# The S4D kernels of an embedding layer: operands with the batch innermost, and complex products as three instructions over both parts

### Which function is being tuned?

```python
def _L0_tok_ref(log_dt, inv_A_real, A_imag, B_ri, C_ri, L):   # L = 256, C_ri = x
    dt = jnp.exp(log_dt)
    A = -jnp.exp(inv_A_real) + 1j * A_imag
    B = B_ri[..., 0] + 1j * B_ri[..., 1]
    C = C_ri[..., 0] + 1j * C_ri[..., 1]
    dtA = A * dt[:, None]
    dA = (1.0 + dtA / 2) / (1.0 - dtA / 2)
    C_term = C * B[None]
    log_dA = jnp.log(dA)
    V = jnp.exp(log_dA[:, :, None] * jnp.arange(L))
    K = 2.0 * jnp.einsum('chn,hnl->chl', C_term, V).real
    return K.astype(jnp.float32)

h = _L0_tok_ref(L0_tok_log_dt, L0_tok_inv_A_real, L0_tok_A_imag, L0_tok_B_ri, x, 256)
h = jnp.concatenate([h, _L0_txt_ref(x_txt, L0_txt_W, L0_txt_b)], axis=1)
h = h + _L0_attn_ref(_layernorm(h, axis=-1), L0_attn_w_qkv, L0_attn_w_out, L0_attn_b_out)
h = h + _L0_ffn_ref(_layernorm(h, axis=-1), ...)
```

### Which lines change?

The scaled inputs `CB`, the input `xT_` and the coefficients `CC` now have the batch c as the innermost dimension (`CB` is r h c, `CC` is r h a c), and the real and imaginary parts of each lie in one tile with a dimension r. The powers are kept as `PR` (real part) and `PI` (imaginary part twice, with a minus sign and without). A complex product is three instructions over both parts: `u * fr`, `u` with its parts exchanged `* fi`, and the sum; before it was four products and two sums, each over one part. `CB` holds its imaginary part negated, so the copy for a = 0 needs no sign and is one instruction. Each squaring step writes the imaginary part twice. The scaled inputs are made in two halves of 64 channels, the second ahead of chunk 2. The tiles from which the kernels are stored moved out of the arena, and `kern_d` has a ahead of c. The layout of `x` is arranged on the host.

```diff
         qk_d = nc.dram_tensor("qk_d", (2, 2, 3, DH * NH, T), bf16, kind="Internal").ap()
-        kern_d = nc.dram_tensor("kern_d", (2, NB, LA, P, LB), f32, kind="Internal").ap()
+        kern_d = nc.dram_tensor("kern_d", (2, LA, NB, P, LB), f32, kind="Internal").ap()
...
         with nc.sbuf_tensor("ssm_arena", [P, 32512], f32) as arena:
-            xT_ = take(2 * NB * P, "p (r c h) -> p r c h", r=2, c=NB)
-            CB = [take(NB * P, "p (c h) -> p c h", c=NB) for _ in range(2)]
-            PW = take(9 * 2 * P, "p (k r h) -> p k r h", k=9, r=2)
-            VV = [[take(HC * LB, "p (h b) -> p h b", h=HC) for _ in range(2)] for _ in range(2)]
-            CC = [[take(HC * NB * LA, "p (h c a) -> p h c a", h=HC, c=NB) for _ in range(2)] for _ in range(2)]
-            TM = [take(HC * LB // 2, "p (h b) -> p h b", h=HC) for _ in range(4)]
-            KS = [take(512, "p (h b) -> p h b", h=8) for _ in range(3)]
-            KS.append(hid[:, :, :].rearrange("p e t -> p (e t)")[:, 0:512].rearrange("p (h b) -> p h b", h=8))
+            xT_ = take(2 * P * NB, "p (r h c) -> p r h c", r=2, h=P)
+            CB = take(2 * P * NB, "p (r h c) -> p r h c", r=2, h=P)
+            PR = take(9 * P, "p (k h) -> p k h", k=9)
+            PI = take(9 * 2 * P, "p (k r h) -> p k r h", k=9, r=2)
+            VV = [take(2 * HC * LB, "p (r h b) -> p r h b", r=2, h=HC) for _ in range(2)]
+            CC = [take(2 * HC * LA * NB, "p (r h a c) -> p r h a c", r=2, h=HC, a=LA) for _ in range(2)]
+            TM = [take(HC * LB, "p (n) -> p n") for _ in range(2)]
+            KS = [a[:, :, :].rearrange("p e t -> p (e t)")[:, 0:512].rearrange("p (h b) -> p h b", h=8)
+                  for a in (xnT, attnT, xn2T, hid)]
             assert at[0] <= 32512
...
         Bi = prm[:, 3 * P:5 * P].rearrange("p (r h) -> p r h", r=2)
+        Bs = xn[:, :, :].rearrange("p t d -> p (t d)")[:, 0:3 * P].rearrange("p (r h) -> p r h", r=3)
         zt = xn2[:, :, :].rearrange("p t d -> p (t d)")
...
             act.wait_ge(kern_ev, u + 1)
-            dst = kern_d[:, :, :, 8 * u:8 * u + 8, :].rearrange("s c a h b -> (s c a) h b")
+            dst = kern_d[:, :, :, 8 * u:8 * u + 8, :].rearrange("s a c h b -> (s a c) h b")
             act.dma_start(dst, KS[u % 4]).then_inc(kern_st[u % 4], 16)
...
             sp.dma_start(Bi, B_ri).then_inc(s_par, 16)
-            for c in range(0, NB, NB // 2):
-                sp.dma_start(xT_[:, :, c:c + NB // 2, :], x[:, :, c:c + NB // 2, :]).then_inc(s_x, 16)
+            for c in range(0, P, P // 2):
+                sp.dma_start(xT_[:, :, c:c + P // 2, :], x[:, :, c:c + P // 2, :]).then_inc(s_x, 16)
             sp.dma_start(ids[:], x_txt).then_inc(s_ids, 16)
...
                     sp.dma_start(gbuf[b % 2][:, s, :].rearrange("p (a b) -> p a b", a=LA),
-                                 kern_d[s, b, :, :, :].rearrange("a h b -> h a b")).then_inc(rows_in[b % 2], 16)
+                                 kern_d[s, :, b, :, :].rearrange("a h b -> h a b")).then_inc(rows_in[b % 2], 16)
...
             sp.wait_ge(tails, 16 * NE)
+            sp.wait_ge(home_scat, 16 * SLOTS * NB)
...
             for q in range(NCH):
-                act.wait_ge(cb_done, 2)
+                act.wait_ge(cb_done, q // 2 + 1)
                 if q >= 2:
 
                     act.wait_ge(kern_full, 4 * (q - 1))
-                for r, sign in ((0, 1.0), (1, -1.0)):
-                    S.activation(CC[q % 2][r][:, :, :, 0],
-                                 CB[r][:, :, q * HC:(q + 1) * HC].rearrange("p c h -> p h c"),
-                                 ACT.Copy, scale=sign).then_inc(chunk_a0, 1)
+                S.copy(CC[q % 2][:, :, :, 0, :], CB[:, :, q * HC:(q + 1) * HC, :]).then_inc(chunk_a0, 1)
...
         def _(dve):
-            TM0 = [t.rearrange("p h b -> p (h b)")[:, 0:P] for t in TM]
+            TM0 = [TM[0][:, n * P:n * P + P] for n in range(2)]
             pre = Steps(dve, pre_dve, 10**6)
             pre.start((None, 0))
 
-            def cmul(step, re, im, ur, ui, fr, fi, tmp, neg=False):
-
-                step.add(V.tensor_tensor(tmp[0], ur, fr, ALU.mult))
-                step.add(V.tensor_tensor(tmp[1], ui, fi, ALU.mult))
-                step.add(V.tensor_tensor(tmp[2], ur, fi, ALU.mult))
-                step(V.tensor_tensor(tmp[3], ui, fr, ALU.mult))
-                step.add(V.tensor_tensor(re, tmp[0], tmp[1], ALU.subtract))
-                if neg:
-                    step(V.scalar_tensor_tensor(im, tmp[2], -1.0, tmp[3], ALU.mult, ALU.subtract))
-                else:
-                    step(V.tensor_tensor(im, tmp[2], tmp[3], ALU.add))
+            def cmul(step, res, u, fr, fi, shape):
+
+                n = math.prod(shape)
+                one, two = (t[:, 0:n].rearrange("p (r h w) -> p r h w", r=2, h=shape[1]) for t in TM)
+                step.add(V.tensor_tensor(one, u, fr, ALU.mult))
+                step(V.tensor_tensor(two, u[:, ::-1, :, :], fi, ALU.mult))
+                step(V.tensor_tensor(res, one, two, ALU.add))
...
             pre(V.reciprocal(t2, t2))
-            pre.add(V.tensor_tensor(PW[:, 0, 0, :], t3, t2, ALU.mult))
-            pre.add(V.scalar_tensor_tensor(PW[:, 0, 1, :], zi, 2.0, t2, ALU.mult, ALU.mult))
-            pre(V.tensor_scalar(Bi, Bi, 2.0, None, ALU.mult))
+            pre.add(V.tensor_tensor(PR[:, 0, :], t3, t2, ALU.mult))
+            pre.add(V.scalar_tensor_tensor(PI[:, 0, 1, :], zi, 2.0, t2, ALU.mult, ALU.mult))
+            pre.add(V.tensor_scalar(Bs[:, 0, :], Bi[:, 0, :], 2.0, None, ALU.mult))
+            pre.add(V.tensor_scalar(Bs[:, 1, :], Bi[:, 0, :], -2.0, None, ALU.mult))
+            pre(V.tensor_scalar(Bs[:, 2, :], Bi[:, 1, :], -2.0, None, ALU.mult))
+
+            def plus(k):
+
+                return PI[:, k, int(k < 6), :]
+
+            def minus(k):
+
+                return PI[:, k, int(k >= 6), :]
+
             for k in range(7):
-                a, c = PW[:, k, 0, :], PW[:, k, 1, :]
+                a, c = PR[:, k, :], plus(k)
                 pre.add(V.tensor_tensor(TM0[0], a, a, ALU.mult))
                 pre.add(V.tensor_tensor(TM0[1], c, c, ALU.mult))
-                pre(V.scalar_tensor_tensor(PW[:, k + 1, 1, :], a, 2.0, c, ALU.mult, ALU.mult))
-                pre(V.tensor_tensor(PW[:, k + 1, 0, :], TM0[0], TM0[1], ALU.subtract))
-            cmul(pre, PW[:, 8, 0, :], PW[:, 8, 1, :], PW[:, 6, 0, :], PW[:, 6, 1, :],
-                 PW[:, 7, 0, :], PW[:, 7, 1, :], TM0)
-
-            dve.wait_ge(s_x, 16 * 2)
-            for g in range(2):
-                cs_ = slice(8 * g, 8 * g + 8)
-                br, bi = (Bi[:, r, :].unsqueeze(1).to_broadcast([P, 8, P]) for r in range(2))
-                tmp = [t.rearrange("p h b -> p (h b)").rearrange("p (c h) -> p c h", c=8) for t in TM]
-                cmul(pre, CB[0][:, cs_, :], CB[1][:, cs_, :], xT_[:, 0, cs_, :], xT_[:, 1, cs_, :], br, bi, tmp)
+                pre.add(V.scalar_tensor_tensor(minus(k + 1), a, -2.0, c, ALU.mult, ALU.mult))
+                pre(V.scalar_tensor_tensor(plus(k + 1), a, 2.0, c, ALU.mult, ALU.mult))
+                pre(V.tensor_tensor(PR[:, k + 1, :], TM0[0], TM0[1], ALU.subtract))
+            t4 = [TM[1][:, n * P:n * P + P] for n in range(4)]
+            pre.add(V.tensor_tensor(t4[0], PR[:, 6, :], PR[:, 7, :], ALU.mult))
+            pre.add(V.tensor_tensor(t4[1], plus(6), plus(7), ALU.mult))
+            pre.add(V.tensor_tensor(t4[2], PR[:, 6, :], plus(7), ALU.mult))
+            pre(V.tensor_tensor(t4[3], plus(6), PR[:, 7, :], ALU.mult))
+            pre.add(V.tensor_tensor(PR[:, 8, :], t4[0], t4[1], ALU.subtract))
+            pre.add(V.tensor_tensor(plus(8), t4[2], t4[3], ALU.add))
+            pre(V.scalar_tensor_tensor(minus(8), t4[2], -1.0, t4[3], ALU.mult, ALU.subtract))
+
+            def scaled_inputs(g):
+
+                dve.wait_ge(s_x, 16 * 2)
+                hs = slice(P // 2 * g, P // 2 * g + P // 2)
+                sh = [P, 2, P // 2, NB]
+                cmul(pre, CB[:, :, hs, :], xT_[:, :, hs, :], Bs[:, 0:2, hs].unsqueeze(3).to_broadcast(sh),
+                     Bs[:, 2, hs].unsqueeze(1).unsqueeze(3).to_broadcast(sh), sh[1:])
                 dve.sem_inc(cb_done, 1)
 
             ck = Steps(dve, chunk_dve, 10**6)
             ck.start((None, 0))
             for q in range(NCH):
                 hp = slice(q * HC, (q + 1) * HC)
-                vr, vi = VV[q % 2]
-                cr, ci = CC[q % 2]
+                vv, cc = VV[q % 2], CC[q % 2]
+                if q % 2 == 0:
+                    scaled_inputs(q // 2)
                 if q >= 2:
 
                     dve.wait_ge(kern_full, 4 * (q - 1))
-                ck.add(V.memset(vr[:, :, 0:1], 1.0))
-                ck.add(V.memset(vi[:, :, 0:1], 0.0))
-                ck.add(V.tensor_copy(vr[:, :, 1], PW[:, 0, 0, hp]))
-                ck(V.tensor_copy(vi[:, :, 1], PW[:, 0, 1, hp]))
+                ck.add(V.memset(vv[:, 0, :, 0:1], 1.0))
+                ck.add(V.memset(vv[:, 1, :, 0:1], 0.0))
```

(28 more changed lines are left out.)

### What does the profiler show before the change?

The page is one execution under the profiler, slowest core; times in us unless marked ns, Lnnn a source line. Parts: engine busy times, 40 slices in busy tenths (PEclk is TensorE's granted clock), DMA queues, the critical chain, the costliest instruction groups (busy, mean ns, idle before and its releaser), DMA issues. The chain is left out here.

```text
span 1630.6 us, 24585 instructions
## 1 busy us (share of the span) xinstructions
PE 1128.8 (69%) x7074; PEld 646.5 (40%) x7075; DVE 1086.3 (67%) x3056; ACT 652.1 (40%) x1551; POOL 440.8 (27%) x416
## 2 busy tenths in 40 slices
PE   0222226788898898898898898898948418888850
PEld 0222212334444444444444444444424316666630
DVE  8999537678778778778778677777723304444447
ACT  1010021455555555555555555555525003333320
POOL 0000021114133234233233232332122304444430
PEclk9966667899999999999999999999979659999985
DMA  5000132234343443343463342442372293444459
GB/s 206 20 33 27 39 88 70 77 84 70 94 92 60 104 91 63 97 93 60 101 86 70 86 97 61 88 88 61 60 171 30 57 218 117 126 122 126 129 168 374
DMA packets 129173, 159.13 MB, mean 98 GB/s; under 512 B 54528, under 2 KB 105728, under 8 KB 127488
## 3 DMA queue, kind: packets, MB, share of 16 engines
q1 hardware_dynamic: 91600, 98.00, 22.5%
q0 software_dynamic: 15552, 35.72, 11.3%
q10 hardware_dynamic: 21920, 24.17, 5.5%
HBM read 92.13 MB, written 67.62 MB: 98 GB/s over the span
## 5 line engine op out<-in xcount | busy, mean ns | idle before, releaser
L1108 DVE TENSOR_REDUCE mx<-bank 128x1 f32<-128x384 f32 x768 | 409.1, 552 | 225.0 <-PE bank L1329 216.1
L739 ACT ACTIVATE EX<-bank 128x384 f32<-128x384 f32 x768 | 371.0, 493 | 403.0 <-PE bank L1342 381.8
L1329 PE MATMUL bank<-KO,QO 96*128 96x384 bf16 x768 | 262.8, 345 | 73.3 <-DVE mx L1108 37.7
L1342 PE MATMUL bank<-QO,KO 99*128 99x384 bf16 x768 | 258.2, 338 | 35.8 <-ACT EX L739 32.7
L1353 PE MATMUL bank<-EX,VP 128*32 128x384 f32 x1536 | 171.8, 520 | 0.8 <-ACT EX L739 0.8
L614 POOL DMA_INDIRECT home_d<-homes,pos x96 | 93.4, 973 | 270.7 <-DVE pos L1064 246.3
L1329 PEld LDWEIGHTS bank<-KO,QO 96*128 96x128 bf16 x768 | 77.0, 100 | 196.9 <-DVE mx L1108 86.8
L652 POOL DMA_INDIRECT y_d<-moe_arena,xm x112 | 108.9, 972 | 161.0 <-DVE moe_arena L1184 108.8
L1413 PE MATMUL bank<-moe_arena 128*128 x448 | 120.3, 392 | 40.2 <-issue 34.4
L594 POOL TENSOR_TENSOR R<-RC 128x768 f32<-128x768 f32 x32 | 47.0, 1469 | 369.7 <-DVE RC L974 369.7
L1174 DVE SCALAR_TENSOR_TENSOR moe_arena<-moe_arena,bank 128x128 f32<-128x128 f32 x112 | 32.2, 288 | 171.9 <-ACT moe_arena L796 171.0
(11 more groups left out here) (181 smaller groups left out, 1916.8 us busy)
## 6 DMA issues: line engine op xcount, KB each, us to landing
qk_d<-TQ SPq DMA_DIRECT2D x64, 288.0 KB, 2.8
moe_arena<-x_d SPq DMA_DIRECT2D x112, 128.0 KB, 2.2
QO<-qk_d SPq DMA_DIRECT2D x64, 192.0 KB
KO<-qk_d SPq DMA_DIRECT2D x64, 192.0 KB
moe_arena<-y_d SPq DMA_DIRECT2D x12, 1024.0 KB, 7.6
QO<-qk_d SPq DMA_DIRECT2D x64, 96.0 KB
KO<-qk_d SPq DMA_DIRECT2D x64, 96.0 KB
h_d<-h ACTq DMA_DIRECT2D x16, 384.0 KB
```

Of the source, the lines that this page charges most:

```text
L739: S.activation(EX[:, i % EXN, :], PB[(UNITS * n + i) % 2][:, 0:T], ACT.Exp).then_inc(exp_done, 1)
L1108: V.tensor_reduce(mx[:, t, h:h + 1], PA[(UNITS * b + i) % 3][:, 0:T], AX.X, ALU.max, negate=True)\
L1329: PE.matmul(PA[w % 3][:, 0:T], QO[b % 2][0:OPS, h, t * P:(t + 1) * P], KO[b % 2][0:OPS, h, :], start=True, stop=True).then_inc(a_full, 1)
L1342: PE.matmul(PB[w % 2][:, 0:T], KO[b % 2][0:OPS + 3, h, t * P:(t + 1) * P], QO[b % 2][0:OPS + 3, h, :], start=True, stop=True).then_inc(b_f ...
```

### How long did it take before?

| | before |
|---|---|
| median of 3 runs | 1641.85 us (1637.04 to 1643.51) |
| the profiled execution, its own time | 1632.44 us |
| its span | 1630.6 us |
| PE busy in the span | 1128.8 us (69%) |
| DVE (VectorE) busy | 1086.3 us (67%) |
| ACT (ScalarE) busy | 652.1 us (40%) |
| POOL (GpSimd) busy | 440.8 us (27%) |
| DVE busy, 0 to 160 us | 151.06 us |
| PE busy, 0 to 160 us | 27.93 us |

### What did the forecast say?

Until about 173 us only VectorE was taken to bound the kernel. Four chunks at 7.7 us save 31 us, squaring and the rest lose 2 us, net 29 us: 1613 us, range 1603 to 1623.

### Did it help?

Run time went down by 1.6%.

| | before | after |
|---|---|---|
| median | 1641.18 us (1637.04 to 1643.51, 4 runs) | 1616.12 us (1613.83 to 1617.70, 4 runs) |
| the profiled execution, its own time | 1632.44 us | 1613.83 us |
| its span | 1630.6 us | 1611.8 us |
| DVE busy | 1086.3 us, 3056 instructions | 1058.7 us, 2964 instructions |
| first layernorm on ACT starts at | 206.25 us | 177.88 us |

The ratio is 0.9836, 95% interval 0.9808 to 0.9864: 25 us faster. A second series, in a later job, gave 1636.27 and 1608.57 us, ratio 0.9823 (0.9802 to 0.9844).

The account below looks back on a forecast made before the run.

Parts of the forecast that it names:

- VectorE alone sets the head: Until about 173 us only VectorE matters; TensorE waits 24 us for the last chunk; VectorE's savings move the end equally.
- An instruction costs 0.07 us beside its elements: On VectorE, about 1.04 ns per element plus 0.07 us per instruction; 15 fewer in a chunk's powers save 1.0 of 16.0 us.
- The coefficient products fall to the contiguous rate: Per chunk on VectorE, nine instructions of 1.14 us plus fences, 10.9 us instead of 17.6 us: 6.7 us saved.
- Three free dimensions, the reversed half and the doubly broadcast factor cost nothing: In VectorE's fused products, these access forms were priced at the ordinary element rate, about 1.04 ns per element.
- the forecast's strongest way to a slower kernel: VectorE's new access forms cost about 1.7 ns per element like strided ones; time near 1672 us; slower overall given 0.03.
- Squaring and preparation lose 2 us: On VectorE, seven more 128-element instructions in the squaring loop and two or three in the rest: 2 us lost.
- The scaled inputs themselves: VectorE's scaled inputs keep their element work, so they save about 0.
- 29 us at the head reach the end: Net 29 us saved on VectorE moves the end by as much; later stages unchanged, TensorE's clock may shift a few us.

### Why was the prediction right?

The main cause: VectorE's coefficient products no longer read with a step of 512 bytes and write with a step of 16 bytes. With the new layouts and still six instructions per complex product, their 512-element instructions were busy 0.69 us, where they had been busy 1.01 to 1.07 us, and the kernel took 1615.18 us, 21.1 us less than the kernel before (1636.27 us on the same chip). The changed kernel, with three instructions per product, took 1608.57 us there: the fusion is worth the other 6.6 us. With the fusion alone, in the old layouts, the kernel took 1633.14 us, 5.5 us less than the kernel before (1638.67 us in that series).

The forecast was 1613 us, and the medians are 1616.12 and 1608.57 us in two series. Step by step, where the head is all that runs ahead of the first layernorm:

- **VectorE alone sets the head.** Right. TensorE waited 24.1 us for VectorE's last chunk before and 16.6 us after, and from the start of that chunk on TensorE to the first layernorm it is 34.1 us before and 34.4 us after. The whole chain moved with VectorE: the first layernorm starts at 177.88 us, where it was 206.25 us.
- **An instruction costs 0.07 us beside its elements.** Right. It was read from two 64-element instructions 0.14 us apart and from 1.04 ns per element. The power table of a chunk has 15 instructions fewer and went from 16.01 to 14.99 us. The 24 instructions saved per chunk and the 6 of the scaled inputs, 102 in all, are worth 7.4 us by the start of the layernorm (185.26 us with six instructions per product, 177.88 us with three), 0.07 us each. The Trainium skill, "VectorE: DVE Perf Modes", in its section on the TRN2 errata, says that a fixed latency is paid per instruction, once for a large tile and again for each small one, with a measured fixed term of about 150 cycles; at the 0.96 GHz of its table that is 0.16 us, an estimate. The busy time here agrees: 0.22 us for 64 elements leaves 0.15 us. But the starts of queued instructions lie closer (0.14 us apart at 0.22 us busy), and only 0.07 us of it counted here.
- **The coefficient products fall to the contiguous rate.** Right, and the largest term: 10.9 us per chunk was forecast, 11.14 us measured, down from 17.64 us. The saving of 6.7 us per chunk was 6.5 us: beside nine starts of 1.14 us, 10.26 us, the forecast left 0.64 us for VectorE's waits for its own results, and they took 0.88 us (five of about 0.12 us, and 0.30 us ahead of the next chunk). The Trainium skill, "SBUF — State Buffer", section "Specifications (TRN2)", says that the memory has lines of 16 bytes and that full bandwidth needs at least two hits per line. The runs agree: with float32 sums written with a step of 8 bytes, two to a line, 1024 elements took 1.226 us as in one run, and with a step of 16 bytes, one to a line, 1.97 us.
- **Three free dimensions, the reversed half and the doubly broadcast factor cost nothing.** Right: that they cost as much as a strided access was the forecast's strongest way to a slower kernel, 1672 us. The second input product has all three and 2048 elements and was busy 2.28 us; the coefficient products, with 1024, were busy 1.22 us: both lie on the line of 1.04 ns per element.
- **Squaring and preparation lose 2 us.** Right: the first product of the scaled inputs starts at 25.02 us and not 23.21 us, 1.8 us. The scaled inputs themselves, which the forecast left at nothing, save 0.4 us.
- **29 us at the head reach the end.** Right within the noise: the head gained 28.4 us, and the medians moved by 25.1 and 27.7 us, with intervals of 22.3 to 31.5 and 25.5 to 32.4 us (worked out from the intervals of the ratios). In the profiles, 10 us of it were given back in the attention stage in one execution of the changed kernel and 3 us in another, against a single profile of the kernel before whose own time lay 8.7 us below its median. What was given back lies largely in single periods where TensorE stood still for 3 to 4 us while the DMA engines were busy, and then ran at a lower granted clock (0.50 for 5 us in the longest one); the kernel before has such periods too. The few microseconds therefore look like a difference between executions and not a cost of the change. With the changed kernel's head made 28 us longer by writes to a scratch tile, it took 1634.94 us against 1638.67 us, no slower than the kernel before, which speaks against a cost of the new order of the stored kernels. What triggers a stall in one execution and not in another stays open, and so does why that kernel was 3 us quicker than its head explains.

### What carries over to other kernels?

Where one shape has two durations in a profile, compare the access patterns before anything else: here 512 float32 elements took 0.69 us in one place and 1.01 to 1.07 us in another, and reordering the tile so that the innermost loop runs along memory was worth three times what halving the instruction count gave. Price a fused form from the distance between starts of queued instructions (0.07 us beside the elements), not from their busy time (0.15 us), or the gain comes out twice too large. Check that the engine sets the pace up to a milestone behind the change, and read the milestone: two profiles of the changed kernel put the first layernorm at 177.88 and 176.82 us, two of the kernel with six instructions per product at 185.26 and 185.27 us, where the medians of whole runs of the changed kernel, 1616.12 and 1608.57 us, differ by 7.6 us between series.

### What was not expected of the hardware?

- Reading with a step of 512 bytes (1.88 us for 1024 elements) costs a little less than writing with a step of 16 bytes (1.97 us), and both some 1.7 to 1.8 ns per element against 1.04. Writing with a step of 8 bytes was free (1.226 us), so the cost sets in between 8 and 16 bytes on the write side. On the read side only runs of adjacent elements and the step of 512 bytes were timed. That the count of elements per 16 bytes decides fits all of these, but is not shown for reads.
- Fusing saves less where the access is strided: a coefficient product took 5.83 us in six instructions and 5.70 us in three in the old layouts (0.13 us), and 3.86 and 3.65 us in the new ones (0.21 us). Why is not shown.
- A period of the attention stage with a stall of TensorE of 3.85 us took 5.8 us longer than most (67.2 for 61.4 us). A lower clock came right behind the stall: matmuls of 384 columns that were busy 0.33 us took 0.53 us for some 5 us. That this makes up the other 2 us is likely, but no run separates the two.
